# A two-layer decoder on one core: some weight splits and a memset moved to other places in GpSimd's program

### What does this kernel compute?

```python
def _L0_ffn_ref(x, W_base, b_base, W_router, lora_A, lora_B):
    ...
    w = jnp.sum(jax.nn.one_hot(topk_i, n_experts, dtype=xf.dtype) * topk_p[..., None], axis=1)
    h = jnp.einsum('td,erd->ter', xf, lora_A)
    lora_out = jnp.einsum('ter,eor,te->to', h, lora_B, w) * SCALING
    ...
# the mixer: H = 64 heads of 64, G = 8 groups, state 128
proj = jnp.einsum('bld,pd->blp', hidden_states, in_proj_w)   # gate, x, B, C, dt
...
xBC = jax.nn.silu(conv)                                      # causal convolution of 4 taps
dt_p = jax.nn.softplus(dt + dt_bias)
dA = jnp.exp(dt_p * A)
...                                                          # scan over 256 tokens, per head
y = ys + x * D
yn = rmsnorm_by_group(y) * norm_weight * jax.nn.silu(gate)
out = jnp.einsum('bli,di->bld', yn, out_proj_w)
# around each of the six:
x = _layernorm(x + f(x))
```

### What does the change do?

The memset of `cum_rows` goes to the end of GpSimd's list in the block of the first attention's projections, where the semaphore `zeroed` is now raised. In the block of routing and norm GpSimd splits `wdt` and the first six tiles only (`2 + CT` is 6). The four gate tiles (`NX` to `NT1 - 1`) and the output weight of group 0 are split at the beginning of GpSimd's list in the mixer's block, after a wait for the fifth count of `parted` and before the tiles of group 1.

```diff
-def attention_qkv(nc, m, ps, a, loads_sync, loads_scalar):
+def attention_qkv(nc, m, ps, a, s, loads_sync, loads_scalar):
...
             pool.memset(a.v[:, :, :, HD0:HD0 + 1], 1.0).then_inc(v_zero, 1)
+            pool.memset(s.cum_rows[0:64], 0.0).then_inc(s.zeroed, 1)
...
 def start_mixer_splits(pool, m, s):
-    pool.memset(s.cum_rows[0:64], 0.0).then_inc(s.zeroed, 1)
     pool.wait_ge(m.ld_dt, 80)
     split(pool, m, s.wdt[:].rearrange("p k n -> p (k n)"), s.wdt_hi[:].rearrange("p k n -> p (k n)"),
           s.wdt_rest[:].rearrange("p k n -> p (k n)"), s.wdt_cut, s.wdt_split, 0)
-    for j in range(NT1):
+    for j in range(2 + CT):
         pool.wait_ge(s.ld_win[j], 16)
         split_tile(pool, m, s, 0, j)
-    pool.wait_ge(s.ld_wout, 16)
-    split_wout(pool, m, s, 0)
...
+            pool.wait_ge(d.parted, 5)
+            for j in range(NX, NT1):
+                pool.wait_ge(s.ld_win[j], 16)
+                split_tile(pool, m, s, 0, j)
+            pool.wait_ge(s.ld_wout, 16)
+            split_wout(pool, m, s, 0)
             turn(0, True, False)
```

More of the change, by code:

```diff
@@ L566, in layer0 @@
             a.oT = sba("att_oT_all", [P, KD, T])
-            attention_qkv(nc, m, ps, a, loads_sync, loads_scalar)
+            attention_qkv(nc, m, ps, a, s, loads_sync, loads_scalar)
             attention_heads(nc, m, ps, a)
```

### What does the profiler show before the change?

How to read it: one execution, slowest core, us unless ns; L and a number is a source line. 1 busy time by engine, 2 the same in 40 slices (tenths; PEclk the granted TensorE clock), 3 DMA queues, 4 the chain that set the end, 5 groups by cost and what they waited for, 6 DMA issues and landing times. The chain is left out here.

```text
span 1343.6 us, 20256 instructions
## 1 busy us (share of the span) xinstructions
PE 1191.8 (89%) x6224; PEld 900.0 (67%) x6224; DVE 840.6 (63%) x1465; ACT 688.5 (51%) x1450; POOL 783.5 (58%) x638
## 2 busy tenths in 40 slices
PE   7898785879999999999946999999999999999834
PEld 4676343657777777777735777777777777777623
DVE  2466464666866877778566646464646465656586
ACT  0476121455537347265314857575757575757432
POOL 1690047537769678694137848484858585756150
PEclk9699897899999999999977999999999999999956
DMA  9100000212222112120006001010101010200010
GB/s 355 54 2 2 1 1 0 78 31 64 71 70 70 62 55 86 62 70 31 31 18 214 19 32 48 24 54 23 55 19 59 16 62 16 62 0 31 0 36 31
DMA packets 29335, 67.79 MB, mean 50 GB/s; under 512 B 4656, under 2 KB 6384, under 8 KB 26736
## 3 DMA queue, kind: packets, MB, share of 16 engines
q1 hardware_dynamic: 27856, 64.51, 14.8%
q10 hardware_dynamic: 1440, 2.79, 0.6%
HBM read 66.04 MB, written 1.25 MB: 50 GB/s over the span
## 5 line engine op out<-in xcount | busy, mean ns | idle before, releaser
L76 PE MATMUL ps<-xT_hi,mx_win_hi 128*128 128x512 f32 x320 | 136.8, 428 | 4.7 <-DVE mx_xc L1159 4.7
L1159 DVE SCALAR_TENSOR_TENSOR mx_xc<-ps,mx_convw,mx_xc 128x510 f32<-128x510 f32 x144 | 107.1, 745 | 35.6 <-ACT mx_xc L1065 22.9
L77 PE MATMUL ps<-xT_rest,mx_win_hi 128*128 128x512 f32 x320 | 127.1, 397 | 0.0
L78 PE MATMUL ps<-xT_hi,mx_win_rest 128*128 128x512 f32 x320 | 127.1, 397 | 0.0
L1647 DVE CUSTOM_DVE_ANT_0 xa_neg<-ps,xa_nmask 128x512 f32<-128x512 f32 x128 | 88.3, 690 | 58.9 <-PE ps L78 56.4
L91 POOL TENSOR_TENSOR mx_win_hi<-mx_win,zero 128x512 fp32r<-128x512 f32 x80 | 91.3, 1142 | 57.5 <-DMA mx_win<-in_win 57.4
L93 POOL TENSOR_TENSOR mx_win_rest<-mx_win,mx_win_hi 128x512 fp32r<-128x512 f32 x80 | 117.0, 1463 | 6.3
L1563 ACT ACTIVATE xa_prob<-xa_neg,xa_nmax 128x512 f32<-128x512 f32 x128 | 92.6, 723 | 53.1 <-DVE xa_nmax L1647 52.7
L1630 DVE TENSOR_TENSOR xa_neg_rest<-xa_neg,xa_sq_hi 128x512 fp32r<-128x512 f32 x48 | 51.1, 1065 | 82.6 <-ACT xa_sq_hi L1548 82.6
L1660 DVE TENSOR_TENSOR xa_probT_rest<-ps,xa_probT_hi 128x512 fp32r<-128x512 f32 x128 | 87.5, 684 | 15.4 <-ACT xa_probT_hi L1573 14.9
L91 POOL TENSOR_TENSOR mx_wout_hi<-mx_wout,zero 128x512 fp32r<-128x512 f32 x32 | 40.6, 1268 | 84.4 <-DMA mx_wout<-in_wout 84.4
(11 more groups left out here) (287 smaller groups left out, 3443.7 us busy)
## 6 DMA issues: line engine op xcount, KB each, us to landing
mx_win<-in_win SPq DMA_DIRECT2D x80, 256.0 KB, 2.6
xa_win<-in_xwin SPq DMA_DIRECT2D x48, 256.0 KB, 2.6
mx_wout<-in_wout SPq DMA_DIRECT2D x8, 1024.0 KB, 4.8
xa_wout<-in_xwout SPq DMA_DIRECT2D x8, 1024.0 KB, 4.7
ctx<-in_ctx SPq DMA_DIRECT2D x1, 2048.0 KB, 13.9
xa_ctxT<-in_ctxT SPq DMA_DIRECT2D x2, 1024.0 KB, 8.2
wqkv<-in_wqkv ACTq DMA_DIRECT2D x4, 384.0 KB, 7.4
xT<-in_xT SPq DMA_DIRECT2D x4, 256.0 KB, 7.4
```

The costliest lines, as they stand in the source:

```text
L76: pe.matmul(out, a_hi, b_hi, start=start and n == 0, stop=False)
L77: pe.matmul(out, a_hi, b_lo, start=False, stop=False)
L78: last = pe.matmul(out, a_lo, b_hi, start=False, stop=stop and n == len(terms) - 1)
L1159: dve.scalar_tensor_tensor(out=acc[:, :, n:], in0=src[:, :, 0:S - n], scalar=s.convw[:, bass.ds(g, 1), j, KC - 1 - n], in1=acc[:, :, n:], ...
```

### How fast was the old version?

| | |
|---|---|
| time, median of 3 runs | 1343.78 us (1340.38 to 1344.49) |
| profiled execution | 1345.4 us, its span 1343.6 us |
| PE (TensorE) busy | 1191.8 us, 89% |
| DVE (VectorE) busy | 840.6 us, 63% |
| ACT (ScalarE) busy | 688.5 us, 51% |
| POOL (GpSimd) busy | 783.5 us, 58% |
| mean granted TensorE clock | 0.945 |

### What happened to the run time?

The kernel needs nearly the same time, 0.33% less.

The changed kernel takes 1338.6 us (median of 9 runs, 1335.34 to 1340.64) where the kernel before takes 1340.83 us (9 runs, 1339.38 to 1344.99). The measured ratio is 0.9967, with a 95% interval of 0.9951 to 0.9983: faster by a third of a per cent, some 4.4 us. The profiled execution has a span of 1337.5 us.

A forecast was written before the change was run, and what follows sets the result against it. The prediction took the tail of GpSimd's split list to bound the routing and norm block, with VectorE's chain next. Its sum, 6.9 us there plus 1.9 us at the taps, gave 8.8 us: about 1335.0 us, range 1330.0 to 1339.5.

The forecast's parts named there:

- The tail: End of the routing and norm block: with GpSimd's list shortened it ends near 220.0 instead of 226.9, 6.9 us.
- the variance's gain: VectorE's short operations of the variance, in the routing and norm block, should gain 1 to 2 us more.
- the routing's loss: The routing now meets splits where it met the memset; unsized, taken to cancel 1 to 2 us from the variance.
- The taps' earlier start: Convolution in the mixer: taps follow quicker VectorE operations but wait for ScalarE's copy of the steps; 1.9 us gained.
- What the clock might spare at shorter stops: Mixer: shorter stops of TensorE may spare another 1 or 2 us at the lower clock; not summed.
- The largest mis-sized term: Mixer: some 19 us of moved splits push the next group's under VectorE's decay products, perhaps costing 1 to 2 us.
- The strongest way to the other side: Mixer: moved splits make first or next group's tiles late, TensorE waits, about 1349 us; chance of slower 0.04.

### Why was the prediction right in direction and twice too large?

Forecast was 1335.0 us, 8.8 us less than before, in a range of 1330.0 to 1339.5; measured were 1338.6 us and about 4.4 us less, in a second set about 1.6, too little to be told from no change. That 1338.6 us lies in the range is in part luck: the forecast started from 1343.78 us, the median of three runs, and the median of nine was 1340.83, from which the same sum would have given 1332.0, and a range moved along with it would have ended at 1336.6. The trace puts 3.00 us between the start of the routing and the second group of the mixer: 5.30 from the earlier start of the mixer, 0.54 from the earlier taps of the convolution, 1.56 from the convolution itself, less 3.85 in the decay products and 0.55 behind them.

The main cause of the gain is as forecast: the norm's block ended with GpSimd's list, and the splits in that list also slowed VectorE's normalising. With them gone GpSimd is done at 201.0 us instead of 226.9, the normalising operations take 1.91 us instead of 5.23, and the mixer's first product comes 35.97 us after the routing's start instead of 41.27, 5.30 us earlier. The mixer starts 1.29 us behind the end of GpSimd's list before the change, and 1.24 us behind the end of VectorE's after it. That it takes both is shown by the memset moved alone, all splits left in the norm: 5.2 us less in GpSimd's list, normalising still at 5.22 us, VectorE last, mixer 0.97 us earlier, ratio 0.9991 (0.9982 to 1.0001).

The tail was put at 6.9 us. It is 5.30, made of three parts: from the product with the routing weights to the first normalising operation 2.21 us less (17.53 to 15.32), from there to the mixer's first product 6.56 less (13.44 to 6.88), and in the routing ahead of them 3.47 more (10.30 to 13.77). The step that failed here is the one that let the variance's gain, put at 1 to 2 us, and the routing's loss cancel: the gain is 2.21, the loss 3.47. VectorE's short operations with the routing weights, and the four additions of the bias, met splits where they had met the memset. With the memset put back in front of the splits the routing took 10.30 us again, and the mixer's first product came 31.93 us after the routing's start.

The taps' earlier start was put at 1.9 us, on the ground that behind the quicker running sums they would wait for ScalarE's copy of the steps. They do wait for it, but they gain only 0.54 us, because the copy itself comes later: it ends 15.00 us behind the mixer's first product instead of 13.73. Of these 1.27 us 1.08 are seen in the first twelve products, which TensorE ran at the lower clock to the last. What the clock might spare at shorter stops was put at 1 to 2 us and left out of the sum; it came as the 1.56 us of the convolution, where the stop ahead of the fourth tile fell from 4.70 to 2.92 us. The two together, 2.10 us, come near the 1.9 of the sum by luck. Nor is the clock's part sure: with the memset put back the stop was 2.92 us too, and the convolution took 36.05 us, more than the 35.36 before the change.

The largest mis-sized term is the one that was named and left out of the sum: that the moved splits would run under the decay products for 1 to 2 us. They cost 3.85 us (8.87 to 12.72). The trace before had little sign of it, for there GpSimd waited for loads until 284.11 and ran one split beside the last decay products; that split took 1.32 and 1.86 us instead of 1.04 and 1.26. What had to be worked out is when the longer list would be through. Eight splits of 2.3 us, then ten tiles of the second group, begun at 233.30, last to 278.92, over most of the decay products, which begin at 268.68 and end at 281.48. With the output weight's split back in the norm the decay products took 8.93 us and the ratio was 0.9936 (0.9917 to 0.9955).

With both costs taken out at once (memset back, the output weight's split behind the decay products) the kernel took 1335.51 us beside 1340.3 for the change on the same chip, ratios 0.9946 (0.993 to 0.9961) and 0.9988 (0.9971 to 1.0004). In the traces the routing and the decay products make up 7.08 of the 7.82 us between these two kernels; the times differ by 4.8 us. So those two costs are the main part of what the sum lacked. The strongest way to the other side, that TensorE would wait for a late tile, did not come: its new waits are for decay products (1.79 and 2.13 us).

Shown in the traces are the norm's end, the routing's and the decay products' cost, the last two each undone by itself. Left open is the size of the timed gain to better than 2 or 3 us: two sets of runs of the change gave 0.9967 and 0.9988, and by the second the time is the same within 0.3%. Open too is whether the 3.16 us by which the routing began earlier in the profiled run belong to the change.

### What carries over to other kernels?

When work is moved off one engine's list, follow that list on from its new place until it is idle again, and look at what runs beside it there; here the price that counted fell on the neighbour, whose decay products took 12.80 us instead of 8.94, not on the engine that got the work. An operation that a neighbour feels little, here a memset, can be worth more in a busy place than in an idle one, since it keeps other work out of there. An effect that the prediction names and can bound belongs in its sum.

### What was not expected of the hardware?

Operations that take next to nothing alone can each cost a microsecond beside GpSimd: three of the last four short ones of the variance took 0.63, 0.96 and 1.10 us before the change and 0.16, 0.16 and 0.17 after. GpSimd pays as well: beside the decay products its two operations of a split took 1.75 and 1.86 us; just before them, with VectorE idle for most of the time, 1.04 and 1.26 to 1.30.

A shorter stop of TensorE did not mean a sooner return of its clock. Two windows of equal length from the mixer's first product, before and after (core 0; columns: window, length, busy time of PE, PEld, DVE, ACT, POOL each with its count, granted clock, DMA share, GB/s):

```profile
228.00:235.00 7.00, 6.77 (x24) 4.55 (x25) 1.03 (x3) 1.86 (x4) 0.00 (x0) 0.79 0.00 0
```

```profile
219.00:226.00 7.00, 6.23 (x16) 3.75 (x17) 1.03 (x3) 0.27 (x2) 0.00 (x0) 0.55 0.00 0
```

Behind a stop of 7.04 us the granted clock was 0.79 of 2.4 GHz on the mean, behind one of 2.60 us it was 0.55, near the level of 1.2 GHz: all twelve products with the step weight took 0.63 us and more, before the change only the first six, and the stage lost 1.1 us by it (219.77 to 224.92 for the twelve, before 228.23 to 232.30). Ahead of either stop TensorE had only the transposes of the norm, and the granted clock was 0.50 there (213 to 220 us after the change, 216 to 223 us before), so the clock ahead of the stop does not part the two either. In the kernel with the memset moved alone a stop of 2.60 us was followed by nine products at the lower clock. At the fourth tile it was the other way round:

```profile
246.00:252.00 6.00, 5.77 (x15) 4.54 (x16) 4.46 (x7) 0.00 (x0) 0.19 (x1) 0.54 0.29 71
```

```profile
236.00:242.00 6.00, 4.76 (x20) 3.86 (x21) 5.82 (x9) 0.78 (x1) 5.77 (x6) 1.00 0.32 79
```

Behind a stop of 4.70 us the clock was 0.54, behind one of 2.92 us it was 1.00, in the change and in the repeat of it. In the changed kernel with the memset at its old place the same stop of 2.92 us was followed by 0.72 (235 to 241 us), and from the fourth tile to the second broadcast of the sums that kernel took 1.57 us longer (235.37 to 247.11, in the change 237.24 to 247.41), of the 2.25 us that its stage from taps to decay products is longer. The Trainium skill (TensorE: Matmul & The Clock Gate, section "What's actually happening") knows the two levels and has them follow from how busy the engine has been of late; the traces agree in the levels (a granted clock of 0.50 and of 1.00 over whole stretches; one product takes 0.63 and 0.39 us), and show that the length of the last stop alone does not tell which one comes.
